# The local attention's mask, added by TensorE in bf16 behind the scores

## The edit

The mask is copied once to bf16, as is the identity. Behind each half of the scores TensorE adds the mask to the same banks, as a product of the bf16 identity with the bf16 mask. VectorE takes the maxima from PSUM and then writes scores minus maxima from PSUM to SBUF. GpSimd has no work left in stage A. TensorE's transposes and the latent scores wait for the subtraction (`A.ssub`) where they waited for the mask addition (`A.sm`). The table of turns is the same.

```diff
--- before.py
+++ after.py
@@ -302,6 +302,8 @@
         a_gates = sb("a_gates", [P, 32])
         a_mask = [sb(f"a_mask{t}", [P, P]) for t in range(3)]
         a_lmask = sb("a_lmask", [P, TT, LN])
+        a_maskb = sb("a_maskb", [P, 3, P], BF16)
+        identb = sb("identb", [P, P], BF16)
 
         class StageA:
             def __init__(self, u):
@@ -369,6 +371,9 @@
         def a_setup_vector(v):
             for i in range(2):
                 step(v, "vector", v.tensor_scalar(a_gates[:, 16 * i:16 * i + 16], head_of[:, :], a_gate[:, i:i + 1], None, ALU.mult), "setup.gates%d" % i)
+            for t in range(len(QT)):
+                step(v, "vector", v.tensor_copy(a_maskb[:, t, :], a_mask[t][:, :]), f"setup.maskb{t}")
+            step(v, "vector", v.tensor_copy(identb[:, :], ident[:, :]), "setup.identb")
 
         A_UNITS = 2 * len(QT)
 
@@ -386,8 +391,9 @@
                 if u >= 4 and u % 2 == 0:
                     pe.wait_ge(*at(f"A.oT{u // 2 - 2}"))
             for g in range(2):
-                m = pe.matmul(pa[0:qn, g, :].rearrange("p (r k) -> p r k", r=4)[:, :, 0:kn], z.qg[:, 2 * (u % 2) + g, qs:qs + qn],
-                              z.kT[:, :, ks:ks + kn], start=True, stop=True)
+                to = pa[0:qn, g, :].rearrange("p (r k) -> p r k", r=4)[:, :, 0:kn]
+                pe.matmul(to, z.qg[:, 2 * (u % 2) + g, qs:qs + qn], z.kT[:, :, ks:ks + kn], start=True, stop=False)
+                m = pe.matmul(to, identb[0:qn, 0:qn], over(a_maskb[0:qn, u // 2, 0:kn].unsqueeze(1), [qn, 4, kn]), start=False, stop=True)
             m.then_inc(*done("tensor", f"A.s_p{u}"))
 
         def a_turned(pe, t):
@@ -423,7 +429,7 @@
             yield
             a_scores(pe, 0)
             yield
-            pe.wait_ge(*at("A.sm0"))
+            pe.wait_ge(*at("A.ssub0"))
             for i in range(TT):
                 for g in range(2):
                     m = pe.matmul(pa[:, g, 256 * i:256 * i + 256], z.gqT[32 * g:32 * g + 32, P * i:P * i + P],
@@ -456,7 +462,7 @@
                 qs, qn, ks, kn = QT[t]
                 yield
                 if u < A_UNITS:
-                    pe.wait_ge(*at(f"A.sm{u}"))
+                    pe.wait_ge(*at(f"A.ssub{u}"))
                 else:
                     pe.wait_ge(*at(f"A.oT{t - 1}"))
                     pe.wait_ge(*at(f"A.q{o - 1}"))
@@ -492,8 +498,8 @@
             if u >= 2:
                 v.wait_ge(*at(f"A.pT_p{u - 2}"))
             sc = pa[0:qn, :, :].rearrange("p g (r k) -> p (g r) k", k=P)[:, :, 0:kn]
-            step(v, "vector", v.tensor_tensor(z.s[u % 2][0:qn, :, 0:kn], sc, over(a_mask[t][0:qn, 0:kn].unsqueeze(1), [qn, AH // 2, kn]), ALU.add), f"A.sm{u}")
-            mark(v, "vector", v.tensor_reduce(z.mx[u % 2][0:qn, :], z.s[u % 2][0:qn, :, 0:kn], AX.X, ALU.max), f"A.mx{u}")
+            step(v, "vector", v.tensor_reduce(z.mx[u % 2][0:qn, :], sc, AX.X, ALU.max), f"A.mx{u}")
+            mark(v, "vector", v.tensor_tensor(z.s[u % 2][0:qn, :, 0:kn], sc, over(z.mx[u % 2][0:qn, :].unsqueeze(2), [qn, AH // 2, kn]), ALU.subtract), f"A.ssub{u}")
 
         def a_heads(v, t):
 
@@ -644,15 +650,6 @@
                     b_powers(a)
             yield
             norm_scalar(a, "A", 0)
-
-        def a_pool(g):
-            z = SA
-            for u in range(A_UNITS):
-                qs, qn, ks, kn = QT[u // 2]
-                yield
-                g.wait_ge(*at(f"A.mx{u}"))
-                mark(g, "pool", g.tensor_tensor(z.s[u % 2][0:qn, :, 0:kn], z.s[u % 2][0:qn, :, 0:kn],
-                                                over(z.mx[u % 2][0:qn, :].unsqueeze(2), [qn, AH // 2, kn]), ALU.subtract), f"A.ssub{u}")
 
         MT = (SC + P - 1) // P
         ML = SC - (MT - 1) * P
@@ -2084,7 +2081,7 @@
 
         def step_pool(g, names):
             marks.begin()
-            parts = of(names, c=cd_pool(g), a=a_pool(g))
+            parts = of(names, c=cd_pool(g))
             if "c" in parts:
                 parts["h"] = h_pool(g)
             weave(TURNS[names]["pool"], **parts)
```

## What the kernel has to compute

```python
sc = jnp.einsum('bhnid,bhnjd->bhnij', Qb, Kw) / np.sqrt(D)
sc = jnp.where(mask[None, None], sc, -jnp.inf)
p = jax.nn.softmax(sc, axis=-1)
out = jnp.einsum('bhnij,bhnjd->bhnid', p, Vw)
```

## Where the time went without the edit

| | us |
|---|---|
| median of 3 runs | 5999.72 |
| lowest and highest | 5986.45, 6041.11 |
| the profiled execution | 6024.96 |
| its span | 6023.2 |
| TensorE matmuls busy | 5169.5 (86%) |
| VectorE busy | 4341.4 (72%) |
| ScalarE busy | 2921.9 (49%) |
| GpSimd busy | 1670.2 (28%) |

### Its profile

One profiled execution on the slowest core, in us unless ns is written; L12 is line 12 of the kernel. 1 busy time (PEld: TensorE's weight loads), 2 busy tenths in 40 slices (PEclk: granted clock), 3 DMA queues, 4 the chain that ended last, 5 costly groups with the idle time before them and its releaser, 6 DMA issues. The chain is left out here.

```text
span 6023.2 us, 84902 instructions
## 1 busy us (share of the span) xinstructions
PE 5169.5 (86%) x30880; PEld 3906.5 (65%) x30880; DVE 4341.4 (72%) x9756; ACT 2921.9 (49%) x6658; POOL 1670.2 (28%) x513
## 2 busy tenths in 40 slices
PE   4677998989898898989989798998979899898977
PEld 3455766767676675767767575776757677675655
DVE  3467787777768777777877778777777877877653
ACT  1334555545455454545545455554545555454533
POOL 2042323323133322313332231333223133322310
PEclk7768999989899898989989999999999999998999
DMA  1000000000000000000000000000000000000000
GB/s 40 12 1 8 1 12 5 1 15 1 15 1 6 10 1 15 1 15 1 1 15 1 15 1 15 1 1 15 1 15 1 14 3 1 15 1 8 1 8 2
DMA packets 76754, 44.95 MB, mean 7 GB/s; under 512 B 7306, under 2 KB 75892, under 8 KB 76276
## 3 DMA queue, kind: packets, MB, share of 16 engines
q1 hardware_dynamic: 76276, 38.76, 2.4%
HBM read 36.65 MB, written 2.10 MB: 6 GB/s over the span
## 5 line engine op out<-in xcount | busy, mean ns | idle before, releaser
L1797 DVE CUSTOM_DVE_ANT_0 area<-ps,area 128x512 f32<-128x512 f32 (+1 forms) x1024 | 699.5, 683 | 656.3 <-PE ps L1749 649.5
L1739 PE MATMUL ps<-area 128*128 128x128 f32 (+1 forms) x7680 | 1018.5, 278 | 60.5 <-DVE area L1814 53.0
L1749 PE MATMUL ps<-kvT,area 128*128 128x512 f32 (+1 forms) x2048 | 1011.4, 576 | 68.4 <-DVE area L1797 62.9
L1739 PEld LDWEIGHTS ps<-area 128*128 128x128 f32 (+1 forms) x7680 | 934.4, 192 | 105.3 <-DVE area L1814 77.1
L1883 ACT ACTIVATE area<-ps 128x512 f32<-128x512 f32 (+1 forms) x1024 | 583.4, 570 | 852.4 <-PE ps L1729 848.3
L1329 POOL TENSOR_TENSOR area<-area 128x2048 f32<-128x2048 f32 x128 | 577.0, 4508 | 1246.9 <-DVE area L1243 889.8
L1341 POOL TENSOR_TENSOR area<-area 128x2048 f32<-128x2048 f32 x96 | 498.7, 5223 | 1010.3 <-DVE area L1262 897.4
L1729 PEld LDWEIGHTS ps<-ident,area 128*128 128x128 f32 (+1 forms) x3840 | 466.0, 143 | 310.3 <-issue 142.3
L1729 PE MATMUL ps<-ident,area 128*128 128x128 f32 (+1 forms) x3840 | 602.9, 277 | 29.1 <-ACT area L1875 22.1
L1594 POOL TENSOR_TENSOR area<-area 128x1024 f32<-128x1024 f32 x128 | 302.9, 2388 | 1018.2 <-DVE area L1544 572.9
L1875 ACT ACTIVATE area<-area 128x1857 f32<-128x1857 f32 x256 | 471.7, 1843 | 135.1 <-DVE area L1802 134.8
(11 more groups left out here) (377 smaller groups left out, 9280.5 us busy)
## 6 DMA issues: line engine op xcount, KB each, us to landing
area<-in_ctx SPq DMA_DIRECT2D x32, 768.0 KB
e_mask<-in_mask_BxS_bf SPq DMA_DIRECT2D x16, 200.1 KB, 3.3
X<-in_x SPq DMA_DIRECT2D x16, 128.0 KB, 2.1
out<-X SPq DMA_DIRECT2D x16, 128.0 KB, 1.8
area<-in_ctx SPq DMA_DIRECT2D x32, 32.5 KB
kvT<-in_L_ffn_Wq SPq DMA_DIRECT2D x1, 512.0 KB
area<-in_L_ffn_Wk SPq DMA_DIRECT2D x1, 512.0 KB
f_we<-in_L_ffn_We SPq DMA_DIRECT2D x1, 512.0 KB
```

The costliest lines, as they stand in the source:

```text
L1739: m = pe.matmul(pf[:, 2, 0:P], SE.pT[g % E_RING][0:erows(t), t % 4, :], SE.kv[0:erows(t), t, :], start=t == 0, stop=t == ET - 1)
L1749: pe.matmul(pf[:, 0, 0:hi - lo], SE.q[:, h, P * i:P * i + P], kvT[0][:, lo:hi], start=True, stop=True)\
L1797: mark(v, "vector", v.tensor_tensor_reduce(out=z.s[n % 2][:, lo:hi], in0=pf[:, 0, 0:hi - lo], in1=z.neg[:, lo:hi], scale=1.0, scalar=z.mx[ ...
```

## On the chip

Slower: a run takes 2.8% more time than it did.

The changed kernel takes 6182.8 us (median of 4 runs, 6180.22 to 6188.5) against 6006.9 us before (4 runs, 5986.45 to 6041.11). The ratio is 1.0282, with a 95% interval of 1.0253 to 1.0311: slower by 2.8%; the medians differ by 176 us. The profiled execution took 6184.12 us, its span is 6182.1 us.

What follows compares the result with a forecast made beforehand. TensorE's fixed order of work and its short waits with VectorE were taken to set the time. Added matmuls 38, later banks 55, less 28 for GpSimd, gave 65 us over 6000: 6065 us, range 5975 to 6125 us.

Steps and rivals of the forecast that it cites:

- The 192 bf16 matmuls: Added on TensorE in stage A, 384 or 512 columns each: some 0.2 us apiece at half the f32 slope, 38 us in all.
- The banks come free up to 1.2 us later: TensorE's transposes must await VectorE's second pass in 96 units: 115 us at most, half expected to survive, about 55 us.
- GpSimd's relief: Stage A's 1.9 us GpSimd subtraction removed: stretched VectorE operations may shorten, other GpSimd work starts earlier, 28 us back.
- the rival: GpSimd's 96 operations, 180 us, hold up VectorE and queued softmax work; kernel ends at 5930 us; faster by over 1%: 0.12.

## Review

### Why the prediction was wrong

The forecast was 6065 us, in a range from 5975 to 6125 us, and slower by over 1% with a chance of 0.51. The direction was right. The size was not: 176 us were lost and 65 forecast, and the time lies outside the range.

**Main cause.** The largest part of the loss that a run isolates is that TensorE gets the two PSUM banks back one VectorE pass later. The pass that copied the scores out used to come first; now the maxima come first, and the pass that empties the banks second. With only TensorE's waits for the banks moved to the end of VectorE's second pass, and no instruction changed, the kernel before went from 6023.5 to 6089.5 us: 66 us, a ratio of 1.0123 where the whole change has 1.0282. Two further parts were shown by runs: a stall of TensorE at the top of its loop, which came with the instructions' new places (48 us when 24 small matmuls ahead of all steps moved the loop of the kernel before by as many instructions; 41 us won back, or 48 us by the ratios, when eight matmuls moved the changed kernel's loop further), and the bf16 matmuls themselves (32 us, the difference between a kernel with them and one with as many instructions only ahead of the loop).

**Step by step.**

- *The 192 bf16 matmuls occupy TensorE some 0.2 us each, 38 us.* Right: 0.22 us between starts in the trace, 32 us between two runs (0.6% or 38 us by their ratios). Half the f32 slope (106 ns for 128 columns) was a fair way to it.
- *The banks come free up to 1.2 us later in 96 units, 115 us at most, and half of it is caught up: 55 us.* The mechanism was right and the term a little small: the run with only the waits moved lost 66 us. Near that figure came luck too, as the loss is not spread as forecast. In the 12 steps behind a return the transposes lose 5.2 us a step in that run, 1.3 us of it is won back at stage C's matmuls, and 2.0 us a step in the mean are missing at its end, 24.5 us in the 12 together. So there more than half of it was caught up. But 33 us were lost before the first return, most of it in the two steps ahead of the loop. These lost 9.1 and 14.5 us, more than seven delays of 1.22 us each (the latent scores wait for the banks as well); in the second the granted clock was lower too (0.79 against 0.83 from 340 to 640 us). The forecast took all 16 steps to be alike.
- *GpSimd's relief shortens stretched VectorE operations and lets other GpSimd work start earlier: 28 us back.* This term failed. VectorE's busy time is 4343.2 us against 4341.4 us, and the line whose longest case of 3911 ns I had put down to stage A's subtraction still has one of 3908 ns. In the kernel before 62 of that line's 336 operations took over 700 ns; each of them overlaps a GpSimd operation of another stage, and none overlaps stage A's subtraction. Nor does any other VectorE operation that took over 100 ns more than the median of its line and form, so the trace gives the rival no support either, that GpSimd's subtractions (180 us in the forecast, 168 us in the trace) hold up VectorE. GpSimd had been waiting for VectorE anyway, 407.6 us for stage A's maxima and 315.2 us in stage C; without the subtraction the latter rose to 869.7 us. A maximum far above its median tells that something stretched the operation, not what. The timeline of the kernel before would have told what, start and us of each:

```profile
3252.69 6.54 POOL L1341 TENSOR_TENSOR area<-area 128x2048 f32<-128x2048 f32 x1
3256.11 3.41 DVE L925 TENSOR_TENSOR area<-area 128x258 f32<-128x258 f32 x1
```

  The VectorE operation, 428 ns as a rule, ends 0.3 us behind a GpSimd operation of stage C, which the change leaves alone. The Trainium skill, "SBUF — State Buffer", sections "Terms" and "Who interferes with whom", says that the pair of SBUF ports that the two share goes to one of them for a whole instruction, and that a VectorE instruction with two SBUF inputs contends there with a GpSimd instruction that reads SBUF. The trace agrees for this pair, which has all its inputs in SBUF; no run isolates the port.
- *Nothing was forecast for the instruction stream.* This term was missing, put at nothing without a reason. The run with the changed kernel's loop moved took 6142 us. That is still over the 6125 us that the range ends at, so this term alone does not explain the miss; together with the 28 us that GpSimd's relief did not give back, it does (6142 - 28 = 6114 us). In all kernels the first weight load comes 3.4 to 4.3 us behind a taken jump to the loop's top, and 0.12 us behind the one branch that is not taken. Behind the jump, the changed kernel ran one matmul and stood again, 3.0 us from start to start longer than before, 12 times. The stall follows only jumps, no semaphore explains it, and three kernels with the loop's top in one place of the instruction stream (first matmul at record 3262 or 3263) have it while three with it elsewhere (3215 twice, 3278) do not. The Trainium skill, "Runtime: NRT & Kernel Launch", section "Instruction fetch mechanics", says that instructions are fetched in blocks ahead of the engine, and that a taken branch to a target outside the present window waits for a fetch. The trace agrees as far as it goes. That a boundary between two fetched blocks lies there is the explanation I hold, and only argued: the size of a block was not measured.

As a sum: 66 us for the release, 48 us for the stall (with the few microseconds of the matmuls that made it) and 32 us for the mask's matmuls are 146 us of the 176. In ratios, which take each kernel against the kernel before that ran beside it, 1.0123, 1.0086 and 1.0150 / 1.0086 = 1.0063 give 1.0274, and measured is 1.0282. Each ratio has an interval of some 0.3%, together some 0.5% or 30 us. So the times alone can't exclude a gain of the size that was credited to GpSimd's relief; what speaks against it is the trace.

### What to carry to other kernels

When two engines hand a PSUM bank back and forth in a fixed order, put first the pass that empties it: a second pass from the bank took VectorE no longer than one from SBUF here, but the next user of the bank waits for it. How much of that wait the next user catches up depends on what else it has to do: here 2.0 us a step in the mean stayed in the loop and 9.1 and 14.5 us in the two steps at the start. Before crediting a relieved engine, look at whether what it does next was waiting for it, or it for that. And when instructions are added ahead of or in a loop, compare the first matmuls behind the jump back in both traces before reading the difference as the price of the work; a few harmless instructions ahead of the loop tell the two apart.

### What the runs showed of the hardware

- Behind a taken jump to the loop's top TensorE's first weight load came 3.4 to 4.3 us after the branch in all six kernels, and 0.12 us after the branch that was not taken. With the end of the step, TensorE had no matmul for over 10 us at a return, and for 5.9 to 9.5 us where a step was entered without a jump.
- A further 3 us were lost at each return in the three kernels whose loop had its first matmul at record 3262 or 3263 of the stream. Eight added matmuls, 16 instructions, made the changed kernel 41 us faster (0.8% by the ratios).
- With the loop of the kernel before moved to that place, TensorE had the lower clock (1.2 GHz) for 7.4 us of the 10 us behind a return in the mean, against 3.5 us without the stall.
- A bf16 matmul of 512 columns behind an f32 one takes 0.22 us of TensorE from start to start in the loop's steps, while its record reads 381 ns.
- VectorE's maxima over 96 x 1024 f32 values read 1.22 us, from PSUM as from SBUF.
